# Two biases of the last stage moved from bias matmuls on TensorE to adds on GpSimd

**Profiler page.** The page is one execution under the profiler, slowest core; times in us unless marked ns, Lnnn a source line. Parts: engine busy times, 40 slices in busy tenths (PEclk is TensorE's granted clock), DMA queues, the critical chain, the costliest instruction groups (busy, mean ns, idle before and its releaser), DMA issues.

```text
span 1060.6 us, 29854 instructions
## 1 busy us (share of the span) xinstructions
PE 1001.9 (94%) x12048; PEld 476.7 (45%) x12048; DVE 917.0 (86%) x2344; ACT 794.2 (75%) x1521; POOL 235.7 (22%) x365
## 2 busy tenths in 40 slices
PE   2868999999999999999999999999999988999998
PEld 1622444434343434434443434434444433778776
DVE  3879999998989899999989898987999965998874
ACT  5631888787887878887888878786888768767763
POOL 5731122223232314232232222120000001111100
PEclk9965999999999999999999999998999989999999
DMA  3265424342626162516161616161450401363101
GB/s 84 90 190 89 70 48 101 65 97 48 114 62 103 46 123 75 85 60 114 54 102 46 113 46 92 45 131 32 66 80 31 131 13 51 110 194 91 40 21 40
DMA packets 80549, 84.71 MB, mean 80 GB/s; under 512 B 22228, under 2 KB 58137, under 8 KB 80409
## 3 DMA queue, kind: packets, MB, share of 16 engines
q1 hardware_dynamic: 78364, 78.62, 33.7%
q0 software_dynamic: 2048, 4.20, 1.7%
HBM read 48.13 MB, written 34.60 MB: 78 GB/s over the span
## 4 chain that ended last, share of the span: by engine, by line
PE 75%; DVE 9%; issue 6%; ACT 3%; POOL 3%; DMA 2%; SPq 1%; DVEq 0%; POOLq 0%; ACTq 0%
PE psM L905 18%; PE psS L927 18%; PE psO L942 17%; PE psS L1025 5%; DVE b_neg_max L1490 5%; PE psS L1038 3%; PE psO L1038 2%; ACT prob L1206 2%; PE psE L858 2%; DMA max_rows<-mpart_t 1%; PE psE L887 1%; PE psE L827 1%; PE psE L124 1%; PE psM L981 1%; PE psE L874 1%
## 5 line engine op out<-in xcount | busy, mean ns | idle before, releaser
L1490 DVE TENSOR_REDUCE b_neg_max<-psM 128x1 f32<-128x512 f32 x1024 | 646.0, 682 | 58.8 <-PE psM L905 48.1
L1206 ACT ACTIVATE prob<-psS 128x512 f32<-128x512 f32 x1024 | 548.1, 601 | 160.0 <-PE psS L927 156.0
L905 PE MATMUL psM<-ks,qs 96*32 96x512 bf16 x4096 | 416.9, 395 | 13.5 <-DMA ks<-qk_parts 7.1
L927 PE MATMUL psS<-qs,ks 99*32 99x512 bf16 x4096 | 403.9, 385 | 13.1 <-DMA qs<-max_rows 6.9
L942 PE MATMUL psO<-prob,vs 128*17 128x512 f32 x2048 | 267.3, 596 | 1.4 <-ACT prob L1206 1.0
L905 PEld LDWEIGHTS psM<-ks,qs 96*32 96x32 bf16 x4096 | 111.9, 97 | 219.4 <-DVE b_neg_max L1490 125.7
L927 PEld LDWEIGHTS psS<-qs,ks 99*32 99x32 bf16 x4096 | 111.8, 97 | 197.2 <-ACT prob L1206 82.7
L1281 ACT ACTIVATE prob<-psS,b_sb 128x512 f32<-128x512 f32 x64 | 43.9, 687 | 44.7 <-PE psS L1025 44.7
L942 PEld LDWEIGHTS psO<-prob,vs 128*17 128x17 f32 x2048 | 55.1, 97 | 47.7 <-ACT prob L1206 8.8
L556 POOL CAST mpart<-b_both_max 128x16 bf16<-128x16 f32 x32 | 6.3, 196 | 278.5 <-DVE b_both_max L1496 278.5
L505 POOL DMA_INDIRECT a_emb<-in_table,idx_all x64 | 62.8, 982 | 18.6 <-issue 16.7
(11 more groups left out here) (169 smaller groups left out, 941.8 us busy)
## 6 DMA issues: line engine op xcount, KB each, us to landing
qk_parts<-a_qk_part SPq DMA_DIRECT2D x48, 256.0 KB, 2.7
qs<-qk_parts SPq DMA_DIRECT2D x192, 64.0 KB, 3.9
ks<-qk_parts SPq DMA_DIRECT2D x90, 128.0 KB, 4.5
o_cols<-ot SPq DMA_DIRECT2D x32, 256.0 KB, 2.1
v_rows<-a_vrow SPq DMA_DIRECT2D x16, 272.0 KB, 2.3
vs<-v_rows SPq DMA_DIRECT2D x8, 544.0 KB, 6.7
h_rows<-a_emb SPq DMA_DIRECT2D x16, 256.0 KB, 2.1
o_in<-o_cols SPq DMA_DIRECT2D x16, 256.0 KB
```

What stands on the lines that cost most here:

```text
L905: last = nc.tensor.matmul(psM[max_bank[n]][q * HP:(q + 1) * HP, :], qs[buf][0:DATA_ROWS, half, hh, at + q * HP:at + (q + 1) * HP], ks[buf] ...
L927: last = nc.tensor.matmul(psS[unit % SRING][q * HP:(q + 1) * HP, :], ks[buf][0:ROWS, GH * gb + head, tile * P + q * HP:tile * P + (q + 1) ...
L1206: nc.scalar.activation(prob[step % PRING][:, head, :], psS[unit % SRING][:, :], ACT.Exp).then_inc(score_free, 1)
L1490: nc.vector.tensor_reduce(neg_max[e % 2][:, half_keys, unit:unit + 1], psM[max_bank[n]][:, :], AX.X, ALU.max, negate=True).then_inc(max_fr ...
```

**Starting point.**

| what | value |
|---|---|
| median of 3 runs | 1064.07 us |
| the profiled execution: its own time | 1062.62 us |
| its span | 1060.6 us |
| PE busy | 1001.9 us (94%) |
| DVE busy | 917.0 us (86%) |
| ACT busy | 794.2 us (75%) |
| POOL busy | 235.7 us (22%) |
| chain that ended last | PE 75%, DVE 9%, issue 6%, ACT 3%, POOL 3% |
| L1025 PE, first expert layer, 128x512 f32 | x128, 60.6 us busy |
| L542 POOL TENSOR_TENSOR, 128x512 f32, both operands in SBUF | x28, mean 1154 ns |
| L617 POOL TENSOR_TENSOR, 128x4 f32, power | x16, mean 1122 ns |

**Computes.**

```python
h = tok(x)                                  # [8, 1024, 128]
# attention: 8 heads of 16, layernorm of q and k
o = softmax(q @ k.T) @ v
h = h + silu(o) @ w_o + b_o                 # output projection, bias b_o
# experts: top 2 of 64, capacity 128 each, all experts share w1 and w2
n = layernorm(h)
y = gelu(n @ w1.T + b1) @ w2.T + b2         # second layer, bias b2 [128]
out = h + gate * y                          # gate: sum of the kept probabilities of the token
```

**Change tried.** The two bias matmuls of `project` and `down` go, and the first matmul of each tile opens its part of the bank. `b_o` and `b2` are loaded as fp32 rows in all 128 partitions, among the late loads; the split of biases at the start covers three biases rather than five. GpSimd adds `b_o` to the loaded residual rows `h_in` ahead of the residual add on VectorE, which now waits for that. Once the gates of a chunk are there, GpSimd multiplies `b2` by them into `gated`, and adds this to `h2`; the result on VectorE waits for that. The GpSimd work of the tail is laid out in slots.

```diff
         c["w_qkv"] = keep("w_qkv", [P, 3 * DIM])
-        c["bias"] = keep("bias", [BIAS_ROWS, 5 * DIM])
-        c["bias_parts"] = keep("bias_parts", [BIAS_ROWS, 5 * DIM], BF16)
+        c["bias"] = keep("bias", [BIAS_ROWS, 3 * DIM])
+        c["b_o"] = keep("b_o_sb", [P, DIM])
+        c["b2"] = keep("b2_sb", [P, DIM])
+        c["bias_parts"] = keep("bias_parts", [BIAS_ROWS, 3 * DIM], BF16)
         c["cluster_b"] = keep("cluster_b_sb", [P, CLUSTERS])
...
                    (c["bias"][:, 0:DIM], rows(b_q, BIAS_ROWS)), (c["bias"][:, DIM:2 * DIM], rows(b_k, BIAS_ROWS)),
-                   (c["bias"][:, 2 * DIM:3 * DIM], rows(b_v, BIAS_ROWS)), (c["bias"][:, 3 * DIM:4 * DIM], rows(b_o, BIAS_ROWS)),
-                   (c["bias"][:, 4 * DIM:], rows(b2, BIAS_ROWS))],
+                   (c["bias"][:, 2 * DIM:3 * DIM], rows(b_v, BIAS_ROWS))],
         "clusters": [(c["cluster_b"][:, :], rows(cluster_b)), (c["coarse_w"][:, 0:HALF], coarse_w)],
...
                   (c["shift"][:, 0:1], column(be_q)), (c["shift"][:, 1:2], column(be_k)), (c["w_qkv"][:, 2 * DIM:], w_v)],
-        "late": [(c["w_o"][:, :], w_o), (c["router"][:, :], router_t), (c["w1"][:, :], w1_t), (c["b1"][:, :], b1_c),
+        "late": [(c["b_o"][:, :], rows(b_o)), (c["b2"][:, :], rows(b2)), (c["w_o"][:, :], w_o), (c["router"][:, :], router_t), (c["w1"][:, :], w1_t), (c["b1"][:, :], b1_c),
                  (c["w2"][:, :, :], w2_t.rearrange("(k p) n -> p k n", p=P))]}
...
     bias_mean = setting_up.enter_context(nc.sbuf_tensor("bias_mean", [BIAS_ROWS, 2], F32))
-    bias_rest = setting_up.enter_context(nc.sbuf_tensor("bias_rest", [BIAS_ROWS, 5 * DIM], F32))
-    bias_part = [setting_up.enter_context(nc.sbuf_tensor(f"bias_part{n}", [BIAS_ROWS, 5 * DIM], BF16)) for n in range(PARTS)]
+    bias_rest = setting_up.enter_context(nc.sbuf_tensor("bias_rest", [BIAS_ROWS, 3 * DIM], F32))
+    bias_part = [setting_up.enter_context(nc.sbuf_tensor(f"bias_part{n}", [BIAS_ROWS, 3 * DIM], BF16)) for n in range(PARTS)]
     setting_up.close()
...
     gate = ring("gate", WAYS, [P, TILES])
+    gated = ring("gated", 2, [P, TILES, DIM])
     hid = prob
...
     o_done = late("o_done")
+    h_biased = late("h_biased")
+    bias_gated = late("bias_gated")
+    h2_gated = late("h2_gated")
     t_tanh_done = late("tanh_done")
...
 
-            for u in range(CHUNKS):
-                w = u % WAYS
-                pool.wait_ge(eps_done, u + 1)
-                nc.gpsimd.tensor_tensor(rstd[w][:, :], var_eps[w][:, :], c["neg_half"][:, 0:TILES], ALU.pow).then_inc(t_root_done, 1)
-                pool.wait_ge(t_root_done, u + 1)
-                nc.gpsimd.tensor_tensor(t_offset[w][:, :], t_neg_mean[w][:, :], rstd[w][:, :], ALU.mult).then_inc(t_rstd_done, 1)
+            def add_out_bias(u):
+                if real(u):
+                    w = u % WAYS
+                    pool.wait_ge(h_loaded[w], (u // WAYS + 1) * 16)
+                    nc.gpsimd.tensor_tensor(by_tile(h_in[w][:, :]), by_tile(h_in[w][:, :]),
+                                            c["b_o"][:, :].unsqueeze(1).to_broadcast([P, TILES, DIM]), ALU.add).then_inc(h_biased, 1)
+
+            def add_gated_bias(u):
+                if real(u):
+                    w = u % WAYS
+                    pool.wait_ge(gate_done, u + 1)
+                    nc.gpsimd.tensor_tensor(gated[u % 2][:, :, :], c["b2"][:, :].unsqueeze(1).to_broadcast([P, TILES, DIM]),
+                                            gate[w][:, :].unsqueeze(2).to_broadcast([P, TILES, DIM]), ALU.mult).then_inc(bias_gated, 1)
+                    pool.wait_ge(bias_gated, u + 1)
+                    nc.gpsimd.tensor_tensor(h2[u % HELD][:, :, :], h2[u % HELD][:, :, :], gated[u % 2][:, :, :],
+                                            ALU.add).then_inc(h2_gated, 1)
+
+            def t_root(u):
+                if real(u):
+                    w = u % WAYS
+                    pool.wait_ge(eps_done, u + 1)
+                    nc.gpsimd.tensor_tensor(rstd[w][:, :], var_eps[w][:, :], c["neg_half"][:, 0:TILES], ALU.pow).then_inc(t_root_done, 1)
+                    pool.wait_ge(t_root_done, u + 1)
+                    nc.gpsimd.tensor_tensor(t_offset[w][:, :], t_neg_mean[w][:, :], rstd[w][:, :], ALU.mult).then_inc(t_rstd_done, 1)
+
+            for u in range(WAYS):
+                add_out_bias(u)
+            for u in range(WAYS):
+                t_root(u)
+            for v in SLOTS_V:
+                a, b = 2 * v, 2 * v + 1
+                add_out_bias(a + 4)
+                add_out_bias(b + 4)
+                add_gated_bias(a)
+                add_gated_bias(b)
+                t_root(a + 4)
+                t_root(b + 4)
 
...
                         pe.wait_ge(res_done, u - 5)
-                    add_bias(nc, c, projection(u)[:, :], 3 * DIM, DIM)
                     pe.wait_ge(t_silu_done, u + 1)
...
                         last = nc.tensor.matmul(projection(u)[:, t * DIM:(t + 1) * DIM], so[u % WAYS][:, t * P:(t + 1) * P],
-                                                c["w_o"][:, :], start=False, stop=t == TILES - 1)
+                                                c["w_o"][:, :], start=True, stop=True)
                     last.then_inc(o_projected, 1)
...
                         pe.wait_ge(h2_done, u + 5)
-                    add_bias(nc, c, psD[u % 2][:, :], 4 * DIM, DIM)
                     pe.wait_ge(gelu_done, (u + 1) * FK)
...
                             last = nc.tensor.matmul(psD[u % 2][:, t * DIM:(t + 1) * DIM], hid[u % WAYS][:, k, t * P:(t + 1) * P],
-                                                    c["w2"][:, k, :], start=False, stop=t == TILES - 1 and k == FK - 1)
+                                                    c["w2"][:, k, :], start=k == 0, stop=k == FK - 1)
                     last.then_inc(down_done, 1)
...
                     dve.wait_ge(o_projected, u + 1)
-                    dve.wait_ge(h_loaded[w], (u // WAYS + 1) * 16)
+                    dve.wait_ge(h_biased, u + 1)
                     nc.vector.tensor_tensor(h2[u % HELD][:, :, :], by_tile(projection(u)[:, :]), by_tile(h_in[w][:, :]),
...
                     w = u % WAYS
-                    dve.wait_ge(gate_done, u + 1)
+                    dve.wait_ge(h2_gated, u + 1)
                     dve.wait_ge(down_done, u + 1)
```

**Forecast.** The prediction took TensorE to bound the tail, where the change acts. From 1064.1 us it took 6.0 us for matmuls, added 0.8 us for waits and took 1.0 us for the start: 1057.9 us, range 1054 to 1063.

**After the run.** About level: a run takes 0.26% more time than it did.

The changed kernel takes 1066.62 us (median of 20 runs, 1062.94 to 1070.31), the kernel before in the same series 1064.18 us. The ratio is 1.0026, with a 95% interval of 1.0015 to 1.0037: slower by a quarter of a per cent, where 0.6% faster was forecast. The ratios in this document are given with their intervals and are not quite the quotient of the two medians (here 1.0023).

The account below looks back on a forecast made before the run.

Parts of the forecast that it names:

- 28 bias matmuls: Tail: removing 28 bias matmuls at 0.215 us each frees TensorE of 6.0 us; the slot would be 19.2 us.
- 0.8 us in waits: Tail: with VectorE close behind TensorE, waits between them lose 0.8 us of the matmul gain.
- None feeds TensorE directly ... So nothing is added to the path.: Tail slots: six GpSimd operations of 128x512, 6.9 us a slot, were taken to add nothing to the path.
- way to slower: Tail: GpSimd work stretches VectorE operations by half, 3.5 us a slot, about 1075 us; slower by over 0.5% had chance 0.06.
- VectorE within 6% of TensorE: Tail slot: VectorE has 18.1 us of work against a slot of 19.2 us, so TensorE stays the bound.
- the four bias matmuls in the last attention steps: Last attention steps: four of the 32 removed bias matmuls lie there and were given no gain.
- the band within 0.5%: Whole kernel: the outcome of a time within 0.5% of the kernel before, chance 0.34.
- the shorter start: Start: fewer early loads and a narrower split save 1.4 us, of which 1.0 us stays after waits for gathers.

**Why the prediction was wrong.**

**The main cause.** The change moved the adds to GpSimd, an engine with time to spare. But each of its operations on 128x512 elements takes 1.0 to 1.7 us, and a VectorE operation with two inputs in SBUF that comes in this time is held until GpSimd's is over. In the last attention steps two divides of VectorE took 3.26 us in place of 1.25 us; ScalarE stood behind them, and TensorE behind ScalarE. From the 976th to the 992nd exponential of the attention scores it was 16.6 us in place of 12.9 us, 3.7 us lost. In the tail, a product on the way to the next projection took 1.38 us in place of 0.42 us. With the same instructions and the same waits, but GpSimd operations of 4 elements in place of 512, the kernel was faster than the kernel before by 0.60% (interval 0.34 to 0.86%; 4.7 us by the medians), and with the full operations slower by 0.26% (2.4 us by the medians). That difference is 7 us by the medians and 9 us by the ratios, and in the traces those last attention steps and the tail shrink by 4.0 and 4.3 us: this is the hold. Moving the same operations to other times, with none left out, brought 0.40% under the kernel before.

**Right: what the matmuls are worth.** I said that TensorE bounds the tail and that its 28 bias matmuls there are worth 6.0 us less 0.8 us in waits. With GpSimd operations of 4 elements the tail shrank from 161.7 to 157.1 us, 4.7 us for the 5.2 us forecast. The waits between VectorE and TensorE, for which I took off 0.8 us, are not what made the difference: a slot without bias matmuls is TensorE's alone. The term was a little large, since a slot shrank by 0.67 us and not by 0.86 us; blocks of matmuls that stood behind a bias matmul now take up to 0.10 us longer.

**The step that failed.** "None feeds TensorE directly ... So nothing is added to the path." I looked at the results of GpSimd's operations and when they are needed, which was right: in the steady slots no wait on them shows. What VectorE loses while they run I put at nothing in the sum, and named it only as a way to slower. By my own numbers the slack was thin, VectorE within 6% of TensorE. In a slot GpSimd's work held one VectorE operation for 0.25 us and another for 0.96 us, and of the 0.67 us gained a slot only 0.33 us was left. With the bias matmuls kept beside GpSimd's work, a steady slot took 20.08 us as before, though the product was held there as well. An estimate from these numbers fits both: 18.1 us of VectorE work and 1.2 us of hold make 19.3 us, well under TensorE's 20.1 us with the bias matmuls, but level with its 19.4 us without them; and with both so close, the slot took 19.75 us. The change took the slack away and put the hold there in one stroke.

**A place that the prediction left out.** I gave the four bias matmuls in the last attention steps nothing, and forgot that four adds of `b_o` come there. They run in one block of 6.3 us as soon as GpSimd's last work of the attention is done, right beside VectorE's divides. Moving only these four adds to an earlier point, where VectorE takes maxima out of PSUM, brought that stretch back to 12.6 us and the kernel to 0.9982 of before. The first slots were the other place: from the last score exponential to the first `down` (the second expert layer on TensorE) it was 17.8 us in place of 16.3 us, and 15.9 us with operations of 4 elements; there VectorE's silu of chunk 4 took 1.77 us in place of 0.69 us, beside GpSimd's adds of `b_o`.

**The way to slower that I named.** I wrote that the 6.9 us of GpSimd work a slot might stretch VectorE's operations by half, and gave 1075 us for it. The direction was right and the price too high, 3.5 us a slot where VectorE was held for 1.2 us, though GpSimd's work was 7.9 us and not 6.9 us. It is no stretch: operations with two SBUF inputs were held, and so was a comparison with one (below), while reductions, batch statistics and operations with one input in PSUM kept their durations beside GpSimd. The outcome lay between my sum and this case, in the band within 0.5% to which I had given 0.34.

**The start.** I forecast 1.0 us from the shorter start. The trace shows the first exponential of the embedding at 12.12 us in place of 13.61 us, so 1.5 us were there; from then on the path goes over the gather of the embedding rows. With the start put back alone the kernel took 1065.81 us, ratio 1.0007 to before, no slower than the changed kernel. At the first score exponential, some 90 us later, kernels with the same short start lie up to 5.7 us apart (99.5 to 105.2 us), so whether 1 us of it reached the end stays open.

**What to carry to other kernels.**

Before work goes to GpSimd because it is idle, list what VectorE does at that time: an operation with two SBUF inputs (a product, a subtraction, a fused multiply-add) waits until a GpSimd operation that began before it is over, and behind it whatever engine waits for it in its fixed order. Put GpSimd's long operations beside VectorE work that reads PSUM or reduces; here two moves of this kind, with no work removed, turned 0.26% slower into 0.40% faster. And look at every place where the moved work runs, the ramp into the stage too, not only at the steady slot: here the last attention steps lost 3.7 us and the way to the first `down` 1.6 us, while the steady slots still gained 0.33 us each. Operations with one SBUF input are not all safe either, as the list below shows.

**What the runs showed of the hardware.**

- The held operation ends a fixed time after GpSimd's: 0.28 us for a 128x256 fp32 operation that takes 0.42 us alone, both behind a GpSimd operation of 1.42 us and one of 1.33 us.
- The hold goes the other way too. GpSimd's power of 128x4 takes 1.01 us alone and 1.38 us beside VectorE's divides; the product of `b2` and the gates takes 1.42 us where VectorE's silu (two SBUF inputs) started 0.16 us before it, and 1.04 us in the kernel in which it waits until silu is over.
- VectorE operations with one SBUF input and a constant were held as well. The comparison that writes `chosen` (128x256, fp32 to bf16) took 0.54 us at 943.82 us of the changed kernel, beside GpSimd's add, and 0.29 us at 945.17 us, with GpSimd idle. In the two kernels with the gated biases later, an operation of 128x4 took 0.88 us in place of 0.17 us.
- The clock fell behind idle time of TensorE. In the changed kernel TensorE was busy 3.29 of 6.50 us before the clock fell to 0.57 on average over 4 us; in the kernel with the first adds earlier the granted clock is 1.00 in this stretch. The kernel before has its own drops at other places (850 to 860 us at 0.69), and the mean clock of the whole profiled execution was 0.971 there and 0.973 in the changed kernel.
